# Another interleaving of two streams in a twelve-block decoder, with 101 dummy matmuls in place of 87

**Profile.** One profiled execution on the slowest core, in us unless ns is written; L12 is line 12 of the kernel. 1 busy time (PEld: TensorE's weight loads), 2 busy tenths in 40 slices (PEclk: granted clock), 3 DMA queues, 4 the chain that ended last, 5 costly groups with the idle time before them and its releaser, 6 DMA issues.

```text
span 251.2 us, 5730 instructions; the slowest of 8 cores (247.1 to 251.2 us)
## 1 busy us (share of the span) xinstructions
PE 231.2 (92%) x2165; PEld 177.4 (71%) x2165; DVE 165.3 (66%) x535; ACT 140.2 (56%) x402; POOL 41.8 (17%) x94
## 2 busy tenths in 40 slices
PE   7889889899999998799899999789999998998996
PEld 2447357679999998456578755445887875767995
DVE  4274797866675565996864456998599235666654
ACT  2444565536889847486774434676258645345331
POOL 3323401400000010001102312101335220100000
PEclk9999999958999999999999999999999999999999
DMA  6999999400000000860000000000000000000000
GB/s 136 307 316 337 319 322 327 157 3 0 3 1 1 3 0 3 270 234 0 4 0 4 0 3 0 0 3 0 4 0 3 3 0 0 0 3 3 0 3 21
DMA packets 3921, 17.52 MB, mean 70 GB/s; under 512 B 563, under 2 KB 1459, under 8 KB 3126
## 3 DMA queue, kind: packets, MB, share of 16 engines
q1 hardware_dynamic: 3894, 17.16, 21.6%
HBM read 17.02 MB, written 0.13 MB: 68 GB/s over the span
## 4 chain that ended last, share of the span: by engine, by line
PE 66%; DVE 23%; ACT 5%; issue 3%; POOL 3%; DVEq 0%; ACTq 0%; POOLq 0%
PE ps L930 9%; PE ps L956 8%; PE ps L957 8%; PE ps L544 5%; DVE smx L615 4%; DVE p L619 4%; PE ps L536 3%; PE ps L427 3%; PE ps L502 2%; PE ps L439 2%; PE ps L1434 2%; POOL rstd L408 2%; PE ps L1871 2%; PE ps L1421 2%; PE ps L1411 2%
## 5 line engine op out<-in xcount | busy, mean ns | idle before, releaser
L408 POOL TENSOR_TENSOR rstd<-mv,neghalf 128x1 f32<-128x1 f32 x34 | 18.7, 551 | 155.4 <-DVE mv L404 149.8
L956 PE MATMUL ps<-xnT,w_all 128*128 128x128 f32 x192 | 39.1, 287 | 0.0
L957 PE MATMUL ps<-xnT,w_all 128*128 128x128 f32 x192 | 38.4, 283 | 0.0
L930 PE MATMUL ps<-w_all,hT 128*128 128x128 f32 x192 | 31.0, 279 | 1.9 <-DVE acc L1098 0.9
L996 ACT ACTIVATE sg<-ps,gate_half 128x128 f32<-128x128 f32 x64 | 23.8, 372 | 15.7 <-PE ps L957 13.3
L956 PEld LDWEIGHTS ps<-xnT,w_all 128*128 128x128 f32 x192 | 30.2, 198 | 1.2 <-issue 0.6
L957 PEld LDWEIGHTS ps<-xnT,w_all 128*128 128x128 f32 x192 | 30.4, 199 | 0.0
L1054 DVE SCALAR_TENSOR_TENSOR hT<-sg,val 128x128 f32<-128x128 f32 x64 | 18.9, 312 | 13.9 <-ACT val L997 13.8
L930 PEld LDWEIGHTS ps<-w_all,hT 128*128 128x128 f32 x192 | 26.3, 195 | 2.4 <-DVE acc L1098 1.3
L427 PE MATMUL ps<-zeros_bf 128*128 128x512 bf16 x87 | 27.6, 389 | 0.0
L997 ACT ACTIVATE val<-ps,cols 128x128 f32<-128x128 f32 x64 | 23.7, 370 | 0.0
(11 more groups left out here) (308 smaller groups left out, 432.5 us busy)
## 6 DMA issues: line engine op xcount, KB each, us to landing
w_all<-in_w SPq DMA_DIRECT2D x4, 1536.0 KB, 18.2
w_all<-in_w SPq DMA_DIRECT2D x1, 3076.0 KB, 11.6
w_all<-in_w SPq DMA_DIRECT2D x1, 2048.0 KB, 29.8
w_all<-in_w SPq DMA_DIRECT2D x5, 256.0 KB, 23.3
w_all<-in_w SPq DMA_DIRECT2D x1, 768.0 KB, 27.8
w_all<-in_w SPq DMA_DIRECT2D x1, 512.0 KB, 6.8
wide_bias<-in_wide_bias SPq DMA_DIRECT2D x1, 384.0 KB, 8.0
wt<-in_qw SPq DMA_DIRECT2D x1, 384.0 KB, 23.4
```

The source lines that it names most:

```text
L408: nc.gpsimd.tensor_tensor(z.rstd, z.mv[:, 1:2], neghalf[:, :], ALU.pow).then_inc(z.sem["rstd"], 1)
L930: ins = nc.tensor.matmul(z.bank[3][:, 0:D], z.hT[:, e % 2, b, :], m.weights(i, "out"), start=(b == 0), stop=(b == m.nb - 1))
L956: nc.tensor.matmul(gate_ps, m.weights(j, "gate"), z.xnT, start=True, stop=True)
L957: nc.tensor.matmul(value_ps, m.weights(j, "value"), z.xnT, start=True, stop=True).then_inc(z.sem["f_psum"], 1)
```

**Starting point.**

| | before |
|---|---|
| time, median of 3 runs | 252.9 us (252.7 to 253.04) |
| time of the profiled execution | 253.03 us |
| its span on the slowest core | 251.2 us |
| spans of the 8 cores | 247.1 to 251.2 us |
| TensorE busy | 231.2 us (92%) |
| VectorE busy | 165.3 us (66%) |
| ScalarE busy | 140.2 us (56%) |
| cores 0, 6 and 7: span, mean granted clock of TensorE | 250.8, 251.2, 251.1 us, 0.986 |
| the other five: span, mean granted clock | 247.1 to 248.4 us, 1.000 |
| dummy matmuls of the blocks | 87 |

**Reference program.**

```python
x = x + L0_attn(ln(x))              # 16 heads of 8, sliding window, then its own feed-forward of 512
x = x + L0_xattn(ln(x), ctx, mask)  # 77 keys of the context
x = x + L0_ffn(ln(x))               # 8 experts of 512, gated, the best one of each token
x = x + L1_attn(ln(x))              # with rotary embedding
x = x + L1_xattn(ln(x), ctx)
x = x + L1_ffn(ln(x))               # three blocks of two quantized layers with a low-rank part
x = x + L2_attn(ln(x))              # only the top 25 queries of each head attend
x = x + L2_xattn(ln(x), ctx)        # 16 heads of 64
x = x + L2_ffn(ln(x))               # low-rank, GELU
x = x + L3_attn(ln(x))              # linear attention
x = x + L3_xattn(ctx, ctx, ln(x))
x = x + L3_ffn(ln(x))               # 8 experts of 256, the best two
```

**Patch.** All numbers of `TURNS` and `HUMS` come from a search over orders. The new ones come from a search that put four times the price on stretches in which TensorE is little used. Nothing else is changed: 101 of the 406 places issue their dummy, and the four lists of turns are others. By blocks, the dummies of both streams go from 10 to 18 in the first attention and its feed-forward, stay at 11 in the first cross attention and the first mixture of experts, and go from 66 to 72 in all that follows. `hum_pe` and `weave`, which read the tables, stay as they are.

```diff
-TURNS = [[1, 4, 7, 2, 8, 4, 5, 6, 4, 1, 2, 1, 2, 6, 1, 1, 1, 1, 3, 1, 2, 4, 1, 1, 1, 3, 1, 1, 9, 9, 1, 3, 5, 1, 4, 1, 1,
...
+TURNS = [[1, 2, 1, 1, 3, 2, 1, 2, 10, 3, 2, 4, 1, 2, 4, 1, 4, 3, 2, 3, 1, 1, 2, 2, 1, 5, 5, 3, 1, 1, 9, 11, 1, 2, 7, 1,
+          3, 3, 5, 5, 5, 1, 4, 3, 1, 3, 5, 6, 2, 1, 2, 3, 3, 2, 1, 1, 1, 2, 8, 1, 1, 3, 1, 6, 1, 1, 4, 2, 3, 1, 1, 3, 1,
...
-HUMS = ['11001010000001000000000011100011000000000000001000000000000000000000001100000000000000000010010000000000000000000000000001101000110101000000000000000000000000101010110000100001001010001000000010001011101111',
-        '10100000000101000000100011010011000000000000000111001010010000000000010100000000000000001000000100000000000000000001101101011000001000010000000000000101100000011111100100001011000000000010100000000110000']
...
+HUMS = ['11101110000101100100100000100011000000000000001000000000100000000000000000000000000000000001000001010000000000000000000000000101111100000000010000000000010011000111000101001110010011000000000000101100000',
+        '00110000000100000101100100011011100010000010000001101010110000100000010010000001001000100000000000000010011000000001101101011000000000000100000010001001100000011110000000000100000000010011101110010101110']
```

More of the change, by code:

```diff
@@ L178 @@
 V_BIAS = ["L0x", "L1a", "L1x", "L2a"]
-TURNS = [[1, 4, 7, 2, 8, 4, 5, 6, 4, 1, 2, 1, 2, 6, 1, 1, 1, 1, 3, 1, 2, 4, 1, 1, 1, 3, 1, 1, 9, 9, 1, 3, 5, 1, 4, 1, 1,
[17 rows of a table removed]
-HUMS = ['11001010000001000000000011100011000000000000001000000000000000000000001100000000000000000010010000000000000000000000001101000110101000000000000000000000000101010110000100001001010001000000010001011101111',
-        '10100000000101000000100011010011000000000000000111001010010000000000010100000000000000001000000100000000000000000001101101011000001000010000000000000101100000011111100100001011000000000010100000000110000']
+TURNS = [[1, 2, 1, 1, 3, 2, 1, 2, 10, 3, 2, 4, 1, 2, 4, 1, 4, 3, 2, 3, 1, 1, 2, 2, 1, 5, 5, 3, 1, 1, 9, 11, 1, 2, 7, 1,
[19 rows of a table added]
+HUMS = ['11101110000101100100100000100011000000000000001000000000100000000000000000000000000000000000001000001010000000000000000000000101111100000000010000000000010011000111000101001110010011000000000000101100000',
+        '00110000000100000101100100011011100010000010000001101010110000100000010010000001001000100000000000000010011000000001101101011000000000000100000010001001100000011110000000000100000000010011101110010101110']
 HUM_START = 10
```

**Estimate beforehand.** The prediction took TensorE to bound the kernel and summed 252.9 us, minus 3.4 for the clock fall, plus 1.4 for the dummies, with 0 for the order, to 250.9 us, range 249.0 to 254.6 us.

**Effect.** The kernel now needs 0.59% more time.

The changed kernel takes 254.41 us (254.29 to 254.45, 4 runs) against 252.92 us (252.7 to 253.04, 4 runs): a ratio of 1.0059, with a 95% interval of 1.0046 to 1.0072. It is slower by 1.5 us.

The account below looks back on a forecast made before the run.

Parts of the forecast that it names:

- That TensorE bounds the kernel and one place can be won: Whole kernel: TensorE busy 231.2 of 251.2 us; only the clock fall after 48 to 52 us can be won, 3.4 us.
- That the change would fill the stretch from 48 to 52 us and so be rid of the fall: TensorE at 48 to 52 us: the fall is marginal, so filling this stretch a little better ends 3.4 us earlier.
- The size of the fall: Core 6 from 48 to 52 us on: clock at 0.91, 0.50 and 0.74 over three 4 us stretches loses 3.4 us.
- The dummies: 14 more dummies at 389 ns, 5.4 us if all on the path; a quarter counted, 1.4 us added.
- The order: New order of the two streams on all four engines: counted as 0, give or take 1 us.
- The other side named in the prediction: Fall stays on some core, dummies and order cost 1.4 us on top: 254.3 us; slower by over 0.2% given 0.35.

**Why the prediction was wrong.**

The main cause of the measured 1.5 us: the changed turns and dummies make the work itself 1.2 us longer at full clock (222.2 us from the first update of `x` to the last, in place of 221.0), and nothing comes back for it. TensorE's granted clock still falls to half near 51 us, for 6.8 us, on the core that sets the time, and this costs 2.8 us there, as before (2.9 us). Six more dummies in TensorE's wait at 50 us of the changed kernel took the fall away and gave 251.6 us in place of 254.4, with the same 222.2 us of work.

- **That TensorE bounds the kernel and one place can be won: right in the main.** In the kernel before, moving four dummies of the first cross attention and the first mixture and nothing else gave 250.2 us in place of 253.0. TensorE does not bound every stretch: a fall of its clock near 164 us in the changed kernel cost nothing.
- **That the change would fill the stretch from 48 to 52 us and so be rid of the fall: this step failed.** The prediction took 3.4 us off on the thought that a marginal fall goes with any kernel that fills the stretch a little better, and did not ask whether this one does. It does the opposite. On VectorE an expert product that waits 0.43 us for ScalarE now stands in front of an update of `x`, TensorE's wait for a later update grows from 0.92 to 1.36 us, and it is busy for 2.17 to 2.33 us of that stretch, core by core, in place of 2.63 to 3.08. Six of eight cores then lost clock there, not three, though only one of the six for the full 6.8 us. The number of dummies in those blocks stayed at 11, which the prediction read rightly as a warning; but their places count more than their number. Seven of the eleven stand where they stood. In the old order the new places of the other four hold the clock; in the new order they don't.
- **The size of the fall: 3.4 us predicted, 2.8 to 2.9 measured.** The lost clock was counted as if TensorE had set every moment of it. The whole spans, 251.2 and 247.6 us, differ by 3.6 us, but 0.6 us of it come from the later first update of `x` on the slower core. Between two fixed instructions the fall costs 2.9 us.
- **The dummies: 1.4 us predicted for 14 more of them; right in size with the old turns alone.** There the new dummies lengthened the work by 1.1 us. With the new turns they shortened it by 0.6 us. The price behind the 1.4 us, a quarter of 389 ns each, is that of the listed duration; one dummy moves the next matmul by 0.22 us. The part of the thought that held is that the eight added in the first attention and its feed-forward are free: the first update of `x` comes at 24.0 us in both kernels, on average over the cores.
- **The order: 0 us, give or take 1; wrong.** With the old dummies the new turns cost 1.8 us of work. With the new dummies they cost only 0.1 us of work, but they bring the fall back: the old turns with the new dummies took 251.5 us, the changed kernel 254.4. Turns and dummies together cost 1.2 us of work, near the predicted 1.4, but that nearness is luck, as the two terms don't add. Some 0.8 us of it arise behind the first mixture: with the new turns and dummies from there on only, the kernel took 253.8 us and its work 221.8 us.
- **The other side named in the prediction, 254.3 us with the fall still there and dummies and order on top, is what happened.** Its number is right partly by luck: 0.4 us of the 1.5 lie ahead of the first update of `x`.

What stays open: those 0.4 us. The first update comes at 23.3 to 24.9 us from core to core in both kernels, and the core that sets the time was a later one in the profiled execution of the changed kernel (24.86 us, for 24.44). In the traces kept, every core with a long fall near 51 us had its first update at 24.08 us or later, but cores with 24.25, 24.35 and 24.62 us kept their clock; whether the new order makes the long fall likelier on cores that start late was not tested. Nor was it tried which turns behind the first mixture cost the 0.8 us; the timelines at full clock put it in the feed-forward of quantized layers and the attention behind it (0.3 us late at their start, 1.05 us at their end).

**What to carry to other kernels.**

Where the cores of one kernel differ in granted clock, measure the work between two fixed instructions on a core with and on one without the fall: this parts what the clock costs from what the work costs, to 0.1 us. That a search put a higher price on low use of an engine does not show that its result is busier in the stretch that matters; look at the waits there before counting on it. A dummy pays by where it stands: six in a wait of 1.4 us were worth 2.8 us, and moving four with the old turns was worth as much, while the other new dummies cost 1.1 us of work there.

**What the runs showed of the hardware.**

- A fall of the clock costs by where it comes. In the changed kernel the second fall, 3.4 us long near 164 us, cost nothing: core 1, which had both, lost 2.8 us, all of it by 64 us. VectorE is busy for 3.97 and 3.88 of the 4 us from 160 and from 164 us, and TensorE for only 2.63 us of the first of them, at full clock, so it has room there. In the kernel before with four dummies moved, such a fall near 161 us cost 0.4 us. The long falls near 51 us last 6.8 us and cost 2.8 to 2.9 us; the short ones there, 3.4 us, cost 1.5 to 1.6 us.
- The same instructions in the same order meet the fall on some cores and not on others, and on other ones in the next execution. The Trainium skill, "TensorE: Matmul & The Clock Gate" (Part 1: The HAM clock gate, What's actually happening), says that the window in which the gate's monitor watches activity runs free and does not reset when the kernel starts; the trace agrees, as far as the cores of one execution differ (three of eight before, six of eight after) while the work of those that do not fall agrees within 0.1 us.
- A dummy of 512 columns is listed with some 390 ns, but takes less of TensorE's time: in core 4 of the changed kernel one starts at 43.64 us and the next matmul at 43.86 us, 0.22 us later. The same page of the Trainium skill (section "Wait — 56ns, not 53.3ns?") gives 215.7 ns from start to start for 512 columns at the full clock, and the trace agrees.
- In both kernels VectorE is held up by GpSimd just ahead of TensorE's wait near 50 us. While GpSimd multiplies the quantized weights by their scales, an expert product of VectorE takes up to 1887 ns, where the median of the 64 is 292 ns (core 4 of the changed kernel). The timeline of core 4 of the changed kernel:

```profile
49.34 1.85 POOL L1133 TENSOR_TENSOR wt<-wt,scl 128x768 f32<-128x768 f32 x1
```

  The two products of VectorE beside it take 2.09 us together. In the kernel before the same two take 2.10 us, so this hold-up lengthens the wait in both and is not what the change altered. The Trainium skill, "GPSIMD Engine Reference" (section 1. Specifications), says that GpSimd shares its SBUF interfaces with VectorE and contends with its instructions that have two SBUF inputs; the product has two, and the trace agrees. Moving GpSimd's multiplication away was not tried, so what it would give back is not shown.
